# Order of the setup of an attention block: loads of x, foldings of weight rows, transposed tiles and first products

**Profile.** How to read it: one execution, slowest core, us unless ns; L and a number is a source line. 1 busy time by engine, 2 the same in 40 slices (tenths; PEclk the granted TensorE clock), 3 DMA queues, 4 the chain that set the end, 5 groups by cost and what they waited for, 6 DMA issues and landing times.

```text
span 3472.8 us, 59983 instructions
## 1 busy us (share of the span) xinstructions
PE 3382.2 (97%) x23628; PEld 1413.0 (41%) x23628; DVE 2793.1 (80%) x2788; ACT 1952.7 (56%) x2315; POOL 2703.7 (78%) x1387
## 2 busy tenths in 40 slices
PE   3899999999999999999999999999999999999999
PEld 1434444444444444444344344344444444444443
DVE  7888888888788888888888888888888888887776
ACT  3555555555555555555555555655655555555554
POOL 0577887887887887887887877887888878877875
PEclk9999999999999999999999999999999999999999
DMA  3011222222222222222222222222222222221212
GB/s 117 21 46 52 57 67 68 57 67 67 57 64 71 57 61 74 57 58 72 62 58 69 64 59 66 66 60 61 64 66 59 66 67 57 67 68 44 59 53 92
DMA packets 232489, 218.83 MB, mean 63 GB/s; under 512 B 131728, under 2 KB 140048, under 8 KB 232208
## 3 DMA queue, kind: packets, MB, share of 16 engines
q1 hardware_dynamic: 232208, 214.99, 22.1%
HBM read 179.38 MB, written 35.00 MB: 62 GB/s over the span
## 4 chain that ended last, share of the span: by engine, by line
PE 92%; DVE 2%; SPq 1%; DMA 1%; ACT 1%; issue 1%; POOL 1%; DVEq 0%; POOLq 0%; ACTq 0%
PE pv L584 26%; PE side L482 10%; PE side L483 9%; PE side L484 9%; PE tile L527 9%; PE tile L568 6%; PE tile L572 6%; PE tile L570 6%; PE side L494 3%; PE side L496 3%; PE side L495 3%; PE tile L593 2%; DVE prob_all L1067 1%; DMA z_cols<-z_rows 1%; SPq L386 1%
## 5 line engine op out<-in xcount | busy, mean ns | idle before, releaser
L1212 POOL TENSOR_TENSOR key_sums_all<-key_sums_all,prob_all 128x1024 f32<-128x1024 f32 x765 | 1807.7, 2363 | 395.5 <-ACT prob_all L802 330.9
L802 ACT ACTIVATE prob_all<-prob_all,exp_bias 128x1024 f32<-128x1024 f32 x1024 | 1173.2, 1146 | 1136.2 <-DVE prob_all L1067 1119.8
L1051 DVE TENSOR_REDUCE neg_max<-tile 128x2 f32<-128x1024 f32 x1024 | 1245.2, 1222 | 574.0 <-PE tile L527 573.8
L1067 DVE TENSOR_TENSOR prob_all<-tile,shift 128x1024 f32<-128x1024 f32 x1024 | 1215.4, 1208 | 16.0 <-PE tile L572 7.8
L584 PE MATMUL pv<-prob_all,v 128*64 128x512 f32 x4096 | 936.4, 599 | 0.3 <-ACT o_raw L822 0.3
L584 PEld LDWEIGHTS pv<-prob_all,v 128*64 128x64 f32 x4096 | 270.7, 136 | 540.4 <-issue 529.2
L527 PE MATMUL tile<-k_hi,q_hi 64*128 64x512 f16 x2048 | 410.3, 398 | 17.9 <-DVE neg_max L1051 12.7
L568 PE MATMUL tile<-q_hi,k_hi 64*128 64x512 f16 x2048 | 389.2, 376 | 8.0 <-DVE prob_all L1067 8.0
L1209 POOL TENSOR_TENSOR key_sums_all<-prob_all 128x1024 f32<-128x1024 f32 x128 | 302.5, 2363 | 121.2 <-ACT prob_all L802 121.2
L482 PE MATMUL side<-h_hi,w_hi 128*128 128x512 f16 x1016 | 389.2, 383 | 1.8 <-DVE w_lo L1002 1.4
L570 PE MATMUL tile<-q_lo,k_hi 64*128 64x512 f16 x2048 | 389.0, 376 | 0.0
(11 more groups left out here) (119 smaller groups left out, 3232.4 us busy)
## 6 DMA issues: line engine op xcount, KB each, us to landing
shift<-neg_rows SPq DMA_DIRECT2D x256, 256.0 KB, 3.9
denom<-inverse_sums SPq DMA_DIRECT2D x256, 128.0 KB, 3.0
x_res<-in_x SPq DMA_DIRECT2D x120, 256.0 KB, 3.0
out_y<-y_tile SPq DMA_DIRECT2D x120, 256.0 KB, 4.1
x_norm<-in_x SPq DMA_DIRECT2D x58, 512.0 KB, 3.7
group_stats<-channel_stats SPq DMA_DIRECT2D x58, 96.0 KB
z_cols<-z_rows SPq DMA_DIRECT2D x256, 2.0 KB, 2.1
prob_all<-in_L_conv_qkv_w SPq DMA_DIRECT2D x3, 1024.0 KB, 13.2
```

What stands on the lines that cost most here:

```text
L802: act.activation(prob[u % SLOTS], prob[u % SLOTS], ACT.Exp, bias=exp_bias[:, 0:1], scale=SCALE).then_inc(s_exp, 1)
L1051: dve.tensor_reduce(neg_max[qh][:, :, j, kh], bank[:], AX_X, ALU.max, negate=True).then_inc(s_maxed, 1)
L1067: dve.tensor_tensor(prob[u % SLOTS], bank[:], shift[qh][:], ALU.add).then_inc(s_sub, 1)
L1212: pool.tensor_tensor(acc, acc, prob[u % SLOTS], ALU.add).then_inc(s_pool, 1)
```

**Old kernel.**

| | kernel before |
|---|---|
| median of 3 runs | 3475.21 us |
| profiled execution: time, span | 3474.55 us, 3472.8 us |
| TensorE, VectorE, ScalarE, GpSimd busy | 97%, 80%, 56%, 78% |
| the last of the first ten maxima ends | 80.3 us |
| products of uses 4 to 6 (V0, V1, next K0): start, copy of the last starts | 89.4, 97.5 us |
| first tile of the steady part on TensorE | 103.71 us |

**Reference program.**

```python
# x: 16 x 512 x 32 x 32, float32; 8 heads of 64, 32 groups
h = group_norm(x, norm_w, norm_b)
qkv = jnp.einsum('oc,bcl->bol', qkv_w, h.reshape(B, C, L)) + qkv_b[None, :, None]
q, k, v = ...                                   # per head, L = 1024 positions
attn = softmax(q @ k^T * hd ** -0.5)
h = attn @ v
h = jnp.einsum('oc,bcl->bol', proj_w, h) + proj_b[None, :, None]
return h.reshape(B, C, H, W) + x
```

**Patch.** x tiles 4 and 5 are loaded after the queries' rows. Their statistics and the values' bias foldings move ahead of VectorE's wait for the shared statistics. The values' scaling and their maximum stand between the low parts of h. The output's bias foldings, with the wait for value_rows, stand ahead of the fourth first product's low part; the output's scaling stands behind the ten maxima and ahead of the remaining low rows. Row tile 8 moves to fourth place in the order, and TensorE makes uses 4, 5 and 6 behind 8, 12 and 16 transposed tiles; it no longer waits for the low rows at the end of each call of transposed_rows.

```diff
-    ROW_ORDER = (4, 0, 5, 1, 2, 3, 6, 7, 8, 9, 10, 11, 12, 13, 14, 15)
+    ROW_ORDER = (4, 0, 5, 8, 1, 2, 3, 6, 7, 9, 10, 11, 12, 13, 14, 15)
...
# sync
-            for m in range(AHEAD):
+            def load_first_x(m):
                 sp.dma_start(x_home(m), x_tiles[m, :, :]).then_inc(s_x_first[m], 16)
+
+            for m in range(CT):
+                load_first_x(m)
...
             load_rows(1)
             load_rows(0)
+            for m in range(CT, AHEAD):
+                load_first_x(m)
             load_rows(2)
...
# tensor, in transposed_rows
-                pe.wait_ge(s_wlo, last)
...
             transposed_rows(0, 2)
+            pe.wait_ge(s_wlo, 2)
             pe.wait_ge(s_hlo, CT)
             first_products(0, 4)
             pe.wait_ge(s_qkhi, 4)
             first_maxima(0, MAXES_AHEAD)
-            transposed_rows(2, 3 * CT)
-            first_products(4, len(FIRST))
-            transposed_rows(3 * CT, RT)
+            transposed_rows(2, 8)
+            pe.wait_ge(s_wlo, 4)
+            first_products(4, 5)
+            transposed_rows(8, 12)
+            first_products(5, 6)
+            transposed_rows(12, RT)
+            first_products(6, 7)
+            pe.wait_ge(s_wlo, RT)
...
# scalar
-            for n in range(2, 3 * CT):
+            for n in range(2, 8):
                 high_rows(n)
-            for use in range(4, len(FIRST)):
-                first_out(use)
+            first_out(4)
+            for n in range(8, 12):
+                high_rows(n)
+            first_out(5)
             for n in range(3 * CT, RT):
                 scaled_rows(n)
             for n in range(3 * CT, RT):
                 high_rows(n)
+            first_out(6)
...
# vector (scale_columns and largest_in_rows are the two halves of fold_scale)
-            for m in range(AHEAD):
-                dve.wait_ge(s_x_first[m], 16)
-                channel_statistics(m, x_home(m))
+            for m in range(CT):
+                first_statistics(m)
             dve.wait_ge(s_setup_in, 16 * 5)
             fold(1)
             dve.wait_ge(s_w_in[0], 16)
             fold_biases(0)
+            for m in range(CT, AHEAD):
+                first_statistics(m)
+            dve.wait_ge(s_w_in[2], 16)
+            fold_biases(2)
             dve.wait_ge(s_gstats, 16 * CT)
...
-            dve.wait_ge(s_w_in[2], 16)
             for m in range(CT):
                 first_normed_low(m)
-                fold_bias(2 * CT + m, NORM_B)
+                if m == 0:
+                    scale_columns(2 * CT, NORM_W)
+                if m == 1:
+                    largest_in_rows(2 * CT)
             for n in range(2):
                 low_rows(n)
-            fold_scale(2 * CT, NORM_W)
             scale_rows(2 * CT, 3 * CT, False)
             dve.sem_inc(s_vscale, 1)
...
-            for use in range(4):
+            for use in range(3):
                 side_low(Step(None, 0), FIRST[use][1], turns[use % 2])
+            dve.wait_ge(s_vscale_in, 32)
+            dve.wait_ge(s_w_in[3], 16)
+            for t in range(3 * CT, RT):
+                fold_bias(t, V_BIAS)
+            side_low(Step(None, 0), FIRST[3][1], turns[1])
             for n in range(8):
                 reduce_max(n, 0, n, tiles[n % 3])
             max_columns(Step(None, 0), 0)
             for n in range(8, MAXES_AHEAD):
                 reduce_max(n, 1, n - 8, tiles[n % 3])
-            for n in range(2, 3 * CT):
-                low_rows(n)
-            dve.wait_ge(s_vscale_in, 32)
-            dve.wait_ge(s_w_in[3], 16)
-            for t in range(3 * CT, RT):
-                fold_bias(t, V_BIAS)
             fold_scale(3 * CT, V_SCALE)
             scale_rows(3 * CT, RT, False)
             dve.sem_inc(s_rowinv, 1)
+            for n in range(2, RT):
+                low_rows(n)
             side_low(Step(None, 1), K0)
-            for n in range(3 * CT, RT):
-                low_rows(n)
```

More of the change, by code:

```diff
@@ L969, in fold_bias, with scale_columns, largest_in_rows, fold_scale @@
                                               ALU.mult, ALU.add, bias_w[:, t : t + 1]))
-            def fold_scale(t, scale_row):
+            def scale_columns(t, scale_row):
                 scale = rows[:, scale_row : scale_row + 1, :].to_broadcast([P, 4, C])
                 link(dve.tensor_tensor(w_rows(t), w_rows(t), scale, ALU.mult))
+            def largest_in_rows(t):
                 link(dve.tensor_reduce(row_max[:, t : t + 4], w_rows(t), AX_X, ALU.max, apply_absolute_value=True))
+            def fold_scale(t, scale_row):
+                scale_columns(t, scale_row)
+                largest_in_rows(t)
             def fold_biases(part):
@@ L1003, in low_rows, with first_statistics @@
                                   w_hi[:, :, t * P : (t + 1) * P], ALU.subtract).then_inc(s_wlo, 1)
-            for m in range(AHEAD):
+            def first_statistics(m):
                 dve.wait_ge(s_x_first[m], 16)
                 channel_statistics(m, x_home(m))
+            for m in range(CT):
+                first_statistics(m)
             dve.wait_ge(s_setup_in, 16 * 5)
```

**Predicted.** TensorE bounds the 63 pairs behind setup, so only setup's end moves: maxima 4.5 us later, less 2.2 us behind them, net 2.3 us more. Forecast 3477.5 us, range 3474.2 to 3481.0, against 3475.21 us.

**After the run.** New time over old: 1.0021, so close to no change.

| | before | changed |
|---|---|---|
| median of 16 runs each | 3474.32 us | 3481.51 us |
| ratio, 95% interval | | 1.0021 (1.0014 to 1.0027) |
| profiled execution: time, span | 3474.55, 3472.8 us | 3480.13, 3478.3 us |
| last q_lo of the first products starts | 68.03 us | 76.20 us |
| the last of the first ten maxima ends | 80.30 us | 88.47 us |

The change makes the kernel 7.2 us slower by the medians, 5.5 us by the spans of the two profiled executions. The profile of the changed kernel shows where. First the timeline of DMA issues (start, us, queue, line, transfer), the counterpart of the earlier trace rows.

A forecast was written before the change was run, and what follows sets the result against it.

The forecast's parts named there:

- the round trip: In setup, the values' scales and biases go out to DRAM and back ahead of the last q_lo, in 15.3 us.
- scales land: In setup, the values' scales go out at about 54.3 us and the round trip lands at about 69.6 us.
- the four foldings: VectorE's output bias foldings ahead of the last q_lo take 2.9 us, so it starts at 72.5 instead of 68.03 us.
- the ten maxima end later by: The ten maxima behind the last q_lo in setup start and end about 4.5 us later.
- behind the maxima, shorter by: From the end of the maxima to the end of setup: 21.2 us instead of 23.4, hence 2.2 us less.
- strongest way to no loss: Issued earlier, the round trip takes only about 11 us, the foldings almost fit the wait for q_rest; time 3473.5 us.
- The later x tiles: In setup, the later place of two x tiles should matter little; VectorE fills its waits before the statistics return.

**Why the prediction had the cause right and the loss too small.**

**The main cause.** The change puts VectorE's folding of the output's biases, and with it the wait for the values' scales to come back from DRAM, ahead of the last low part of the first queries (q_lo), on which all ten first maxima wait. That q_lo starts at 76.20 instead of 68.03 us, and setup ends 6.75 us later. With the foldings alone put back behind the maxima, the rest of the change kept, it started at 68.14 us, 4.98 of the 6.75 us were gone, and the kernel took 1.0006 of the time before (0.9997 to 1.0015) instead of 1.0021. With the foldings alone moved in the kernel before, setup ended 9.5 us later and it took 1.0032 (1.0019 to 1.0044).

**The kind of loss was forecast.** The prediction named this wait as new on the path, saw that the old place hid the round trip, and gave 3477.5 us with a range up to 3481.0. The median is 3481.51 us, just outside. It reckoned that setup ends 2.3 us later; the traces give 6.75 us (103.71 to 110.46). The terms:

| term | forecast | measured |
|---|---|---|
| scales land (start of the first folding) | 69.6 us | 70.35 us |
| the four foldings | 2.9 us | 5.85 us |
| the ten maxima end later by | 4.5 us | 8.17 us |
| behind the maxima, shorter by | 2.2 us | 1.42 us |

**The step that failed is the foldings' 2.9 us.** They took 5.85, which is 2.95 of the roughly 4.5 us by which setup ended later than forecast; the later landing is 0.75 of them and the smaller gain behind the maxima 0.78. The 2.9 us were taken from where the foldings stood before, at 89 us, with GpSimd idle. In the new place GpSimd makes the low parts of h for two x tiles, from 69.48 to 74.14 us, and the first two foldings took 1.80 and 2.49 us instead of 0.69. With GpSimd's work held back until that q_lo was done, all four took 0.69 us, and the kernel took 1.0004 of the time before (0.9995 to 1.0012), some of it by TensorE's clock (see below). Not every low part comes from VectorE: the rows of GpSimd stood in the trace of before, and the prediction, which put the foldings at 69.6 to 72.5 us, did not lay them beside the new place:

```profile
70.38 2.13 POOL L1189 TENSOR_TENSOR h_lo<-o_lo,h_hi 128x1024 f16<-128x1024 f32 x1 [8.90 <-ACT h_hi L752]
72.69 2.13 POOL L1189 TENSOR_TENSOR h_lo<-o_lo,h_hi 128x1024 f16<-128x1024 f32 x1 [0.18 <-ACT h_hi L752]
```

The Trainium skill, "SBUF — State Buffer", section "Who interferes with whom", has the rule: "A DVE instruction with two SBUF inputs contends with a GpSimd instruction that reads SBUF"; by the page's section "Summary: rules for kernel authors" the second one to issue is blocked until the first finishes. The trace agrees: both foldings ended 0.54 us behind GpSimd's two operations.

**The round trip was nearly right.** The way of the scales and biases out to DRAM and back was forecast at 15.3 us and took 16.3 (54.04 to 70.35 us). Being issued earlier did not make it shorter, which was the prediction's strongest way to no loss.

**The gain behind the maxima was too high by 0.8 us.** The forecast was that setup ends 2.2 us sooner after the maxima than before; it was 1.42. The new order by itself is no gain: with the foldings put back behind the maxima it took 25.1 us to the steady part, against 23.4 before. In the old order folding and scaling (89.23 to 97.4 us) ran beside TensorE's products of V0, V1 and the next K0 (89.4 to 97.5 us) and cost next to nothing. In the new one they come ahead of the low rows, and TensorE waits for these with four tiles transposed. By these runs the change loses 1.7 us by that order and wins 3.1 us by having the foldings out of it; in the old order, with the foldings moved alone, it was 0.45 us.

**The later x tiles do nothing, as forecast.** The statistics come back at 32.35 instead of 31.95 us and the first normalising starts at 39.76 instead of 39.35 us, though the keys' rows are folded from 15.71 instead of 18.07 us: the loads that bring the statistics back are issued at 27.20 instead of 27.05 us. The values' bias foldings, 0.69 us each, do fill the wait that stood there.

**What is not told by setup.** By the medians the loss is 7.2 us, by the profiled spans 5.5, by setup 6.75. The first two pairs take some 1 to 3 us more or less by whether TensorE's granted clock falls for a few microseconds there; from the third pair on, the distance between the two traces stays between 4.9 and 5.9 us. The kernels compared here differ in it: in the one trace of each, the clock fell in the first pair before and not after the change, in the second pair in both, and in neither with the foldings put back. Whether every execution does so is not shown, so time differences of 2 to 3 us between these kernels are not put down to setup alone.

**What to carry to other kernels.**

A wait in one engine's trace is room only for work whose inputs are already there. Before work is moved into it, write down when each input lands (two stores of single 4-byte elements and the loads behind them took 16.3 us here), what the old place hid it under, and which engine runs beside the new place: a duration read from a quiet stretch need not hold next to GpSimd (0.69 us became 1.80 and 2.49 here, for an operation with two inputs in SBUF). Where a program is one list in order, a wait that arrives late holds up everything behind it, wanted or not.

**What the runs showed of the hardware.**

- Two stores of 512 elements of 4 bytes took 8.5 and 11.6 us from issue to landing with nothing else on the queues; loading back 256 KB took 3.5 us (the median of two).
- VectorE's multiply-and-sum over two SBUF operands of 128 x 512 took 0.69 us alone and 1.80 and 2.49 us beside GpSimd operations of 2.1 to 2.4 us; with the foldings alone moved, the one that met such an operation took 1.77 us and ended 0.55 us behind it. The maxima, which VectorE reduces from PSUM, were not touched: in the kernel before, eight of them took the same 9.13 us beside the same GpSimd operations as in the changed kernel with GpSimd idle.
- In the changed kernel TensorE stood still from 67.2 to 78.1 us. Its granted clock went from 1.00 in the stretch from 68 to 70 us to 0.50 (1.2 GHz) in that from 72 to 74, and stood there through the maxima and the first four transposed tiles behind them. These came every 0.85 us, where four at 2.4 GHz took 1.92 us together.
